# Splitting the products of the last expert layer into fp32r parts, with outputs one expert behind

### What is the reference?

```python
w, idx = _gate(xf, wg)                      # 4 experts of 32 for each of 2048 tokens
...
xe = xp[buf_tok].reshape(E, cap, DIM)       # E = 32, cap = 320, DIM = 256
h = jax.nn.silu(jnp.einsum('ecd,edh->ech', xe, w1)) * jnp.einsum('ecd,edh->ech', xe, w3)
out = jnp.einsum('ech,ehd->ecd', h, w2) * buf_w.reshape(E, cap, 1)
y = jnp.zeros((N + 1, DIM), x.dtype).at[buf_tok].add(out.reshape(E * cap, DIM))[:N]
z = jax.nn.silu(xf @ sw1) * (xf @ sw3) @ sw2
return (y + z).reshape(shape)
```

### What was edited?

Each of the three matrices, the turned rows and the hidden values is stored as a high part, rounded to fp32r by ScalarE, and a low part, the difference, by VectorE. Every native product becomes three fp32r ones. TensorE multiplies out expert e - 1 between the two hidden halves of expert e. The rows are weighted on ScalarE and no longer on VectorE. Token indices and weights have four buffers instead of two, so keep_meta waits for the scatters of an earlier expert. The loop body holds four experts instead of two, with four more unrolled ahead of it and four behind it. GpSimd's part is the same but for the counts.

```diff
@@ load_expert, loads of the weights @@
-                    sp.wait_ge(y_done, e * 3 + 4)
+                    sp.wait_ge(w13_lo_made, e + 1)
+                    sp.wait_ge(w2_lo_made, e + 1)
                     load_expert(sp, e + 2, u)
@@ gpsimd @@
             pool.wait_ge(based, 32)
 
-            def run(e, u, i, more):
+            def run(i, c):
+                e = i * 4 + c
                 pool.wait_ge(meta_kept, e + 1)
-                pool.wait_ge(y_kept, e * 3 + 4)
+                pool.wait_ge(y_kept, e * 3 + 3)
                 pool.sem_inc(taken, 1)
                 for j, (at, n) in enumerate(PIECES):
...
                 pool.wait_ge(summed, e * 48 + 48)
                 pool.sem_inc(y_free, 1)
@@ tensor @@
+            def make_hidden(u, f):
+                for k in range(2):
+                    columns = slice(f * P, (f + 1) * P)
+                    for d in range(DC):
+                        for part, (a, x) in enumerate(((w_hi, xt_hi), (w_hi, xt_lo), (w_lo, xt_hi))):
+                            ins = pe.matmul(p_h[:, 2 * k + f, 0:CAP], a[:, u, k, d, columns], x[:, u, d, :],
+                                            start=d == 0 and part == 0, stop=d == DC - 1 and part == 2)
+                ins.then_inc(h_done, 1)
+
+            def multiply_out(e, u, earlier):
+
+                pe.wait_ge(lo_made, e * 2 + 2)
+                pe.wait_ge(w2_lo_made, e + 1)
+                if earlier:
+                    pe.wait_ge(y_kept, e * 3)
+                for j in (0, 2, 1):
                     at, n = PIECES[j]
+                    for f in range(FC):
+                        for part, (h, a) in enumerate(((hidden_hi, w_hi), (hidden_hi, w_lo), (hidden_lo, w_hi))):
+                            ins = pe.matmul(p_y[0:n, j // 2, j % 2 * D:j % 2 * D + D], h[:, u, f, at:at + n], a[:, u, 2, f, :],
+                                            start=f == 0 and part == 0, stop=f == FC - 1 and part == 2)
+                    ins.then_inc(y_done, 1)
+
+            def run(i, c):
+                e, u = i * 4 + c, c % 2
+                pe.wait_ge(w13_lo_made, e + 1)
+                pe.wait_ge(x_lo_made, e + 1)
+                if has(i, c, 1):
+                    pe.wait_ge(h_kept, e * 2 - 1)
+                make_hidden(u, 0)
+                if more(i, c, 1):
+                    turn_rows(i, c + 1)
+                if has(i, c, 1):
+                    multiply_out(e - 1, 1 - u, has(i, c, 2))
+                    pe.wait_ge(h_kept, e * 2)
+                make_hidden(u, 1)
@@ scalar @@
+            def keep_silu(e, f, earlier):
+                act.wait_ge(h_done, e * 2 + (f + 1))
...
+                act.activation(silu[:, f, :], p_h[:, f, 0:CAP], ACT.Silu).then_inc(silu_kept, 1)
...
+            def weigh_rows(i, c, e, earlier):
+
+                act.wait_ge(meta_kept, e + 1)
+                if earlier:
+                    act.wait_ge(y_free, e - 1)
+                for j, done in ((2, 2), (0, 3), (1, 3)):
+                    rows = PIECES[j][1]
+                    act.wait_ge(y_done, e * 3 + done)
+                    act.mul(y_rows[0:rows, c % 2, j, :], p_y[0:rows, j // 2, j % 2 * D:j % 2 * D + D], row_weight[0:rows, c, j:j + 1]
+                            ).then_inc(y_kept, 1)
+
+            def run(i, c):
+                e, u = i * 4 + c, c % 2
+                if has(i, c, 1):
+                    keep_silu(e - 1, 1, has(i, c, 2))
+                if more(i, c, 1):
+                    keep_w13(i, c + 1)
+                if has(i, c, 1):
+                    keep_hidden(e - 1, 1 - u, 1, has(i, c, 3))
+                keep_silu(e, 0, has(i, c, 1))
+                keep_hidden(e, u, 0, has(i, c, 2))
+                if more(i, c, 1):
+                    keep_x(e + 1, 1 - u)
+                if has(i, c, 1):
+                    weigh_rows(i, (c + 3) % 4, e - 1, has(i, c, 3))
+                if more(i, c, 1):
+                    keep_w2(1 - u)
@@ vector @@
+            def split_w13(e, u):
+                dve.wait_ge(w13_hi_made, e + 1)
...
-                dve.wait_ge(y_free, free)
+            def keep_meta(e, u, c, earlier):
+
                 rows = PIECES[2][1]
                 of_expert = bass.ds(e + WEIGHTS_AT, 1)
+                if earlier:
+                    dve.wait_ge(y_free, e - 3)
...
+            def run(i, c):
+                e, u = i * 4 + c, c % 2
+                if has(i, c, 1):
+                    make_hidden(e - 1, 1 - u, 1)
+                if more(i, c, 1):
+                    split_w13(e + 1, 1 - u)
+                make_hidden(e, u, 0)
+                if more(i, c, 1):
+                    split_x(e + 1, 1 - u)
+                    keep_meta(e + 1, 1 - u, (c + 1) % 4, has(i, c, 3))
+                    split_w2(e + 1, 1 - u)
```

More of the change, by code:

```diff
@@ L2573, in l3_ffn @@
         sw1, sw3, sw2 = sb("sw1", [P, DC, F]), sb("sw3", [P, DC, F]), sb("sw2", [P, FC, D])
-        w1, w3, w2 = sb("w1", [P, 2, DC, F]), sb("w3", [P, 2, DC, F]), sb("w2", [P, 2, FC, D])
+        w = sb("w", [P, 2, 3, DC * F])
+        w_hi, w_lo = sb("w_hi", [P, 2, 3, DC, F], F32R), sb("w_lo", [P, 2, 3, DC, F], F32R)
         empty = sb("empty", [P, CLEAR, ROW])
@@ L2585, in l3_ffn @@
         scatter_index = sb("scatter_index", [P, K, TILES], I32)
-        token_index, row_weight = sb("token_index", [P, 2, 3], I32), sb("row_weight", [P, 2, 3])
+        token_index, row_weight = sb("token_index", [P, 4, 3], I32), sb("row_weight", [P, 4, 3])
         z_silu, z_hidden = sb("z_silu", [P, FC, 512]), sb("z_hidden", [P, FC, 512])
-        x_rows, xt = sb("x_rows", [P, 2, 3, ROW]), sb("xt", [P, 2, DC, CAP])
+        x_rows = sb("x_rows", [P, 2, 3, ROW])
+        xt_hi, xt_lo = sb("xt_hi", [P, 2, DC, CAP], F32R), sb("xt_lo", [P, 2, DC, CAP], F32R)
         silu, hidden, y_rows = sb("silu", [P, FC, CAP]), sb("hidden", [P, FC, CAP]), sb("y_rows", [P, 2, 3, D])
+        hidden_hi, hidden_lo = sb("hidden_hi", [P, 2, FC, CAP], F32R), sb("hidden_lo", [P, 2, FC, CAP], F32R)
         p_xt, p_h, p_y = psum("p_xt", [P, DC, 512]), psum("p_h", [P, 4, 512]), psum("p_y", [P, 2, 512])
@@ L2593, in l3_ffn @@
         (loaded, s_loaded, zeroed, cleared, constants, norm_steps, wg_turned, wg_kept, routed, exped, chose, ranked, route_steps,
-         placed, scattered, z_done, z_silu_kept, z_kept, z_out, z_added, x_turned, xt_kept, h_done, silu_kept, h_kept, y_done,
+         placed, scattered, z_done, z_silu_kept, z_kept, z_out, z_added, x_turned, h_done, silu_kept, h_kept, y_done,
          y_kept, y_free, summed, based, copied, meta_kept, weighed, probs_kept, taken) = (sem(n) for n in (
@@ L2597, in l3_ffn @@
             "ranked", "route_steps", "placed", "scattered", "z_done", "z_silu_kept", "z_kept", "z_out", "z_added", "x_turned",
-            "xt_kept", "h_done", "silu_kept", "h_kept", "y_done", "y_kept", "y_free", "summed", "based", "copied", "meta_kept",
+            "h_done", "silu_kept", "h_kept", "y_done", "y_kept", "y_free", "summed", "based", "copied", "meta_kept",
             "weighed", "probs_kept", "taken"))
+        w13_hi_made, w13_lo_made, w2_hi_made, w2_lo_made, x_hi_made, x_lo_made, hi_made, lo_made = (sem(n) for n in (
+            "w13_hi_made", "w13_lo_made", "w2_hi_made", "w2_lo_made", "x_hi_made", "x_lo_made", "hi_made", "lo_made"))
         w_loaded = [sem("w_loaded0"), sem("w_loaded1")]
@@ L2604, in load_expert @@
         def load_expert(sp, e, u):
-            for w, name, inner in ((w1, "L3_ffn_w1", DC), (w3, "L3_ffn_w3", DC), (w2, "L3_ffn_w2", FC)):
-                sp.dma_start(w[:, u, :, :], expert(I[name], e).rearrange("(c p) f -> p c f", p=P)).then_inc(w_loaded[u], 16)
+            for k, (name, inner) in enumerate((("L3_ffn_w1", F), ("L3_ffn_w3", F), ("L3_ffn_w2", D))):
+                sp.dma_start(w[:, u, k, :].rearrange("p (c f) -> p c f", f=inner),
+                             expert(I[name], e).rearrange("(c p) f -> p c f", p=P)).then_inc(w_loaded[u], 16)
         def slot_rows(slots, rows, e, u):
@@ L2618, in experts, with has, more, loads @@
         def experts(engine, run):
[L2620 to L2624, removed]
+            for c in range(4):
+                run(0, c)
+            with engine.Fori(1, E // 4 - 1) as i:
+                for c in range(4):
+                    run(i, c)
+            for c in range(4):
+                run(E // 4 - 1, c)
+        def has(i, c, back=0):
+            return not isinstance(i, int) or i * 4 + c >= back
+        def more(i, c, ahead):
+            return not isinstance(i, int) or i * 4 + c + ahead < E
+        def loads(i, c):
+            return i * 2 + (c // 2 + 1)
         @block.sync
@@ L2643, in _ @@
             sp.dma_start(sums[0:TOKENS, :].rearrange("(t p) d -> p t d", p=P), chip.x[:]).then_inc(based, 16)
-            def run(e, u, i, more):
-                if more:
+            def run(i, c):
+                e, u = i * 4 + c, c % 2
+                if more(i, c, 2):
                     sp.wait_ge(x_turned, e + 1)
@@ L2659, in _ @@
```

(90 more changed lines are left out.)

### What did one profiled run look like?

How to read it: one execution, slowest core, us unless ns; L and a number is a source line. 1 busy time by engine, 2 the same in 40 slices (tenths; PEclk the granted TensorE clock), 3 DMA queues, 4 the chain that set the end, 5 groups by cost and what they waited for, 6 DMA issues and landing times. The chain is left out here.

```text
span 3547.8 us, 46904 instructions
## 1 busy us (share of the span) xinstructions
PE 2918.4 (82%) x13932; PEld 2126.1 (60%) x13933; DVE 1915.0 (54%) x3615; ACT 1427.3 (40%) x2955; POOL 606.7 (17%) x557
## 2 busy tenths in 40 slices
PE   6594659993698698999759999999999997346997
PEld 4493435542687377999636666666666665223664
DVE  4212454513354235444468888888888885442333
ACT  1131544430121012444337767767677776100110
POOL 0202011112202220000101111111111111153554
PEclk8697769995899587999869999999999999667999
DMA  1442010004232101000001000110001000424776
GB/s 36 165 154 76 0 26 13 14 1 188 94 99 69 45 1 48 25 24 0 10 16 31 16 19 21 23 25 19 15 21 26 21 14 2 174 81 114 171 171 138
DMA packets 158714, 195.64 MB, mean 55 GB/s; under 512 B 39057, under 2 KB 129320, under 8 KB 154952
## 3 DMA queue, kind: packets, MB, share of 16 engines
q1 hardware_dynamic: 122072, 131.88, 12.5%
q0 software_dynamic: 22192, 40.13, 4.7%
q10 hardware_dynamic: 14304, 22.02, 1.8%
HBM read 105.38 MB, written 67.80 MB: 49 GB/s over the span
## 5 line engine op out<-in xcount | busy, mean ns | idle before, releaser
L1955 DVE TENSOR_TENSOR l3a_pt_lo<-l3a_pt,l3a_pt_hi 128x512 fp32r<-128x512 f32 (+2 forms) x640 | 461.2, 725 | 91.5 <-ACT l3a_pt L1849 87.0
L1848 ACT ACTIVATE l3a_pt_hi<-l3a_banks 128x512 fp32r<-128x512 f32 (+2 forms) x640 | 382.5, 598 | 315.0 <-PE l3a_banks L1794 254.5
L1849 ACT ACTIVATE l3a_pt<-l3a_banks 128x512 f32<-128x512 f32 (+2 forms) x640 | 377.8, 590 | 0.0
L1929 DVE TENSOR_REDUCE l3a_maxima<-l3a_banks 128x1 f32<-128x1178 f32 x256 | 351.2, 1375 | 2.2 <-PE l3a_banks L1745 1.1
L1794 PE MATMUL l3a_banks<-l3a_pt_hi,l3a_v 128*65 128x512 f32 (+2 forms) x640 | 286.1, 447 | 9.1 <-ACT l3a_out L1863 9.1
L1804 PE MATMUL l3a_banks<-l3a_q,l3a_k 128*128 128x512 f32 (+2 forms) x640 | 256.8, 401 | 6.9 <-ACT l3a_pt L1849 3.2
L1805 PE MATMUL l3a_banks<-l3a_q,l3a_k 72*128 72x512 f32 (+5 forms) x640 | 253.7, 396 | 0.0
L1794 PE MATMUL l3a_banks<-l3a_pt_lo,l3a_v 128*65 128x512 f32 (+2 forms) x640 | 252.4, 394 | 0.0
L1794 PE MATMUL l3a_banks<-l3a_pt_hi,l3a_v_lo 128*65 128x512 f32 (+2 forms) x640 | 252.2, 394 | 0.0
L1745 PE MATMUL l3a_banks<-l3a_k,l3a_q 128*128 128x512 f32 (+1 forms) x768 | 214.4, 389 | 17.3 <-DVE l3a_maxima L1929 16.4
L1745 PEld LDWEIGHTS l3a_banks<-l3a_k,l3a_q 128*128 128x128 f32 x768 | 140.4, 193 | 63.1 <-DVE l3a_maxima L1929 41.2
(11 more groups left out here) (528 smaller groups left out, 6014.6 us busy)
## 6 DMA issues: line engine op xcount, KB each, us to landing
l3f_w<-in_L_ffn_w SPq DMA_DIRECT2D x96, 256.0 KB
l0f_w<-in_L_ffn_W ACTq DMA_DIRECT2D x12, 1024.0 KB
l3f_slots_x<-l3f_empty SPq DMA_DIRECT2D x10, 1168.0 KB, 14.5
l3f_x_rows<-l3f_slots_x SPq DMA_DIRECT2D x32, 292.0 KB
l1f_w<-in_L_ffn_W ACTq DMA_DIRECT2D x18, 512.0 KB
l2f_w<-in_L_ffn_w SPq DMA_DIRECT2D x16, 512.0 KB, 4.5
l3a_q<-l3a_q SPq DMA_DIRECT2D x64, 128.0 KB, 2.3
l3a_k<-l3a_k SPq DMA_DIRECT2D x64, 128.0 KB, 2.3
```

The costliest lines, as they stand in the source:

```text
L1848: act.activation(a.pt_hi[0:rows, n % a.pt_slots, :], a.st_bank[0:rows, n % 2, :], ACT.Exp, bias=bias, scale=scale)
L1849: act.activation(a.pt[0:rows, n % 4, :], a.st_bank[0:rows, n % 2, :], ACT.Exp, bias=bias, scale=scale).then_inc(a.exped, 1)
L1929: dve.tensor_reduce(a.maxima[:, n:n + 1], banks.rearrange("p a b -> p (a b)")[:, 0:KEYS], AX.X, ALU.max).then_inc(a.maxed, 1)
L1955: dve.tensor_tensor(a.pt_lo[0:rows, slot, :], a.pt[0:rows, n % 4, :], a.pt_hi[0:rows, slot, :].bitcast(F32), ALU.subtract).then_inc(a.lo_m ...
```

### What were the times without the change?

| what | value |
|---|---|
| measured time, median of 3 | 3546.13 us (3543.88 to 3548.68) |
| the profiled execution: time, span | 3549.4 us, 3547.8 us |
| starts of the hidden products, most experts | 8.77 us apart (3306.73, 3315.50, 3324.27 in the chain that ended last) |
| scatters of the expert outputs (L2693) | 96, first at 3255.8 us, last at 3534.8 us |
| busy from 3340 to 3400 us | TensorE 60.00, VectorE 23.62, ScalarE 6.12, GpSimd 30.58 us |
| clock and DMA there | granted clock 1.00, DMA share 0.74, 171 GB/s |
| the same from 3520 to 3548 us | TensorE 7.03 of 28 us, DMA share 0.46 |

### Did it help?

Run time went up by 0.66%.

The changed kernel takes 3571.51 us (median of 10 runs, 3559.17 to 3576.34), the kernel before 3546.42 us beside it (10 runs). The ratio is 1.0066, 95% interval 1.0053 to 1.0080: slower. The profiled execution took 3571.7 us with a span of 3570.1 us, 22.3 us more than the 3547.8 us of before.

A forecast was written before the change was run, and what follows sets the result against it. With TensorE faster, the scatter chain was to bound the expert stage at 8.7 us per expert: 6 us saved, about 1 us lost at the start, perhaps another 15 us from shorter landings; likeliest between, 3537 us, range 3516 to 3550.

The forecast's parts named there:

- the length of the scatter chain: GpSimd's scatters in the expert stage: 8.7 us per expert against 8.88 before, so 31 x 0.2 = 6 us saved.
- what TensorE needs: TensorE in the expert stage: 24 x 0.15 + 1.1 + 18 x 0.12 = 6.9 us per expert, 1.9 us less.
- ScalarE and VectorE would keep up: Expert stage: ScalarE at an estimated 5.5 us per expert and VectorE at 5 us stay below 8.7 us.
- the scatters would take the gain: Expert stage: little of TensorE's 60 us over 32 experts expected, since a second chain, the scatters, is nearly as long.
- the hoped-for case: Landing of an expert's last scatter: may fall from 4.6 to 4.1 us where fewer transfers collide, another 15 us saved.
- the saving that did not come: Between experts on GpSimd: with four buffers keep_meta leaves the scatter chain, saving some 0.5 us per expert.
- what a landing depends on: Last scatter of each expert: 4.6 us from third issue, as in late experts, perhaps shorter where fewer transfers collide.
- The way to the other side: Weight loads start during scatters, share DMA queues, stretch landing 0.5 us: period 9.2 us, +10 us, 3556 us; slower, chance 0.14.
- The pipeline was to start: Start of the expert pipeline: about 1 us later than in the kernel before.

### Why was the prediction wrong?

The change made the kernel slower by 0.66% (interval 0.53% to 0.80%), 3571.5 against 3546.4 us. Forecast was 3537 us, faster, in a range of 3516 to 3550 us. The step that failed is the length of the scatter chain, forecast at 8.7 us per expert and measured at 9.73 us where it set the step.

**The main cause.** With a faster TensorE the expert stage is bound by the three scatter-adds of each expert, which may not overlap those of the next. The weight loads of a later expert now start among these scatters, 1.6 to 2.0 us behind the first, where they started 1.5 us ahead of it. The last scatter then lands after 4.9 us on average instead of 3.2 us, so an expert takes 9.46 us where it took 8.88. Four kernels show it. Starting the loads earlier in the changed kernel, with the same work, brought it to 3534.4 us and the landing to 3.7 us; that is 0.8% below the changed kernel, and level with the old one. Starting them later in the old kernel, with nothing else changed, cost it 0.71% (0.52% to 0.90%), as much as the whole change, with landings of 4.85 us; most of that loss, 24.5 us, lies in its first 23 steps, behind which some weights also came too late. The changed kernel without these loads took 3526.4 us, with landings of 3.4 us and steps of 8.23 us, and with one scatter of the three 3479.3 us with steps of 6.82 us.

**Right: what TensorE needs.** 6.9 us per expert was the sum of the parts, from starts 0.12 us apart for 256 columns in fp32r. The trace has 6.83 us at the start of the stage, before the scatters have caught up. The forecast that ScalarE and VectorE would keep up also held: with one scatter per expert, 6.82 us per step.

**Right: that the scatters would take the gain.** TensorE alone could save some 60 us. The forecast let through only what the scatter chain would allow, and that chain did become the bound.

**Wrong: the length of the chain.** It was put at 8.7 us per expert: 3.7 us to issue the three scatters, 4.6 us for the last to land, as in late experts of the old kernel, and 0.9 us to the next scatter, less 0.5 us for index copies taken out of the chain. A landing of 4.1 us was the hoped-for case. In the 20 steps of the changed kernel from the first expert that this chain bounds (3286.34 to 3480.86) it was 9.73 us: 3.74 to issue, 4.93 to land, 1.06 to the next scatter. Of the 1.0 us between, 0.3 is the landing, 0.5 the saving that did not come, and 0.2 the way to the next scatter and the issues, each a little longer than their terms. So the landing alone would have made it 9.0 us.

**Wrong in it: what a landing depends on.** It was treated as a property of the scatter, to be shorter where fewer transfers collide. It goes with the start of the weight loads, and the change moves that start: the new wait for the low part of w2 stands behind the weighting of rows and the index copies, and these wait for the scatters. So once the scatters are the bound, the loads start 1.6 to 2.0 us behind the first scatter of nearly every expert. The way to the other side that the prediction named, loads that start among the scatters, a period of 9.2 us and 3556 us, was this one in kind; it was given a chance of 0.14, and a loss of 10 us where 25 were measured. The old trace held the warning: its experts 24 to 28 (counted from 0), where scatters also set the step and the loads are issued 4.0 to 4.3 us behind the first scatter, follow each other 9.0 to 9.6 us apart with landings of 4.0 to 4.8 us, slower than the 8.77 us of experts bound by TensorE, whose landings take 3.2 us.

**Wrong in it: 0.5 us per expert saved by taking the index copies out of the chain.** In the old kernel 0.87 us lay between the start of these copies and the next scatter (3477.69 to 3478.56), and the prediction took them for the contents of that time. In the changed kernel GpSimd does not wait for them, and 0.93 us still lie between the same two points (3393.58 to 3394.51). From the landing to the next scatter it is 1.00 us in the old kernel with the copies in the chain (3514.54 to 3515.54) and 1.00 us in the changed one without (3393.51 to 3394.51). The copies cost nothing that shows: that time is GpSimd's own way from one expert to the next.

**Mis-sized: the start.** The pipeline was to start about 1 us later; the first scatter came 4.2 us later, and 4.7 us if counted from the end of the shared expert. 2.3 us of it is ScalarE waiting for the weights of expert 2 until 3252.55 us, since it rounds them ahead of the hidden values of expert 0. In the changed kernel without the later loads 17.1 us pass from the end of the shared expert to the first scatter, against 20.2 with them and 15.5 in the old kernel: so the loads make 3.1 us of the delay and the longer chain before the first output 1.6 us.

**How loads reach the scatters.** The loads run on hardware queue 1, the scatters on software queue 0, and still the last landing goes from 3.39 us without the loads to 4.93 us with them. By the Trainium skill, DMA: Bandwidth & Descriptors, section "Queues, rings and completion order", each DMA engine goes round between the queues for which it has work, a packet at a time. The lengthening agrees with such sharing. No run here shows the order within one engine, so why late loads lengthen the landing is not shown, only that they do.

### What carries over to other kernels?

When a stage has a second chain nearly as long as the bounding engine, measure that chain where it bounds already, and ask how its length depends on what else is in flight; here the landing of one scatter took 3.0 to 3.3 us with 768 KB of loads issued 1.3 us or more ahead of the scatters, and 3.9 to 5.6 us with the same loads issued 1.6 to 2.0 us behind the first. A faster engine changes who sets the phase: transfers that used to miss each other may lock together. So issue prefetches on a condition that comes ahead of the wait they would otherwise stand behind.

### What was not expected of the hardware?

**Issuing a scatter takes longer beside a VectorE subtraction from two SBUF tensors.** The third scatter of an expert (64 rows) takes 1.42 to 1.43 us to issue in the old kernel and 1.42 to 1.99 us in the changed one. Timeline of the changed kernel:

```profile
3387.75 1.22 DVE L2963 TENSOR_TENSOR l3f_w_lo<-l3f_w,l3f_w_hi 128x1024 fp32r<-128x1024 f32 x1
...
3388.46 1.81 POOL L2714 DMA_INDIRECT l3f_sums<-l3f_y_rows,l3f_token_index  x1 [0.30 <-issue]
```

They overlap for 0.51 us, and the issue is 0.38 us longer. At 3398.25 the overlap is 0.39 us and the issue 1.69 us, at 3417.52 0.19 us and 1.49 us. In every such case the issue is longer by the overlap less 0.12 to 0.13 us; subtractions that start during an issue do not lengthen it. The Trainium skill, SBUF — State Buffer, section "SBUF: two separate sides", describes a port pair shared by VectorE and GpSimd as "an exclusive lock, not a bandwidth split", also for a VectorE operation with two SBUF inputs against a GpSimd operation that reads SBUF. The lengthening with the overlap agrees with that. No run took the subtraction away alone. But in the changed kernel with earlier loads it seldom reaches the third scatter, and in the old kernel there is none: the issue takes 1.42 to 1.43 us there. It goes with the 0.3 us by which landings without loads stay above 3.1 us: in the changed kernel without the later loads, scatters with issues of 1.46 to 1.49 us landed 3.2 us after their start, those of 1.66 to 1.81 us after 3.3 to 3.6. It does not explain the long landings beside loads, which the old kernel with late loads has at issues of 1.43 us.

**One scatter stalls, at the same place of five kernels.** The third scatter of the 24th expert (expert 23) is issued late in each kernel that issues three per expert: steps of 11.83 us before, 13.14 us after, 10.83 us in the changed kernel with earlier loads, 12.26 us in the old one with later loads, and 10.56 us in the changed one without the later loads. Timeline, changed kernel:

```profile
3482.73 1.56 POOL L2714 DMA_INDIRECT l3f_sums<-l3f_y_rows,l3f_token_index  x1 [0.31 <-issue]
3489.61 1.42 POOL L2714 DMA_INDIRECT l3f_sums<-l3f_y_rows,l3f_token_index  x1 [5.32 <-issue]
```

What GpSimd waits for isn't in the trace. The issue is 2.8 us late in the kernel before and 5.0 us in the changed one, where the landing behind it takes only 3.12 us; the steps are 3.1 and 3.5 us longer than those ahead of them (8.77 and 9.60 us). In the kernel before, the steps of the scatters, 9.0 to 9.6 us, begin right behind it.

**The gap in TensorE's work shows in its clock.** At 6.8 us per expert without gaps the granted clock is 1.00; with gaps of about 2 us per expert it is 0.85 (3300 to 3400 us), 0.86 (3340 to 3400) and 0.89 (3400 to 3460). Products of 256 columns start 0.21 us apart behind a gap of 2.32 us (the first two rows, the lower of the two levels of 1.2 and 2.4 GHz) and 0.12 us apart behind one of 0.86 us (the last two, the higher):

```profile
3388.77 0.41 PE L2796 MATMUL l3f_p_y<-l3f_w_hi,l3f_hidden_hi 128*128 128x256 f32 x1
3388.98 0.41 PE L2796 MATMUL l3f_p_y<-l3f_w_lo,l3f_hidden_hi 128*128 128x256 f32 x1
...
3380.24 0.28 PE L2796 MATMUL l3f_p_y<-l3f_w_hi,l3f_hidden_hi 128*128 128x256 f32 x1
3380.36 0.28 PE L2796 MATMUL l3f_p_y<-l3f_w_lo,l3f_hidden_hi 128*128 128x256 f32 x1
```

It cost this expert nothing: TensorE still finished multiplying out 1.7 us before the scatters freed the rows (3391.97 against 3393.66).
